# First attention of a decoder layer: another order on TensorE, a gate in two buffers, and z scaled by ScalarE

### Which function is being tuned?

```python
scores = einsum('bhnid,bhnjd->bhnij', qc, kc)              # q and k after rope
decay  = where(causal, exp(G[..., :, None] - G[..., None, :]), 0.0)
y      = einsum('bhnij,bhnjd->bhnid', scores * decay, xc)
rms    = sqrt(mean(square(y), axis=-1) + RMS_EPS)
y      = y / rms * gnorm_w
gate   = hidden_states @ Wg.T
y      = y * (gate * sigmoid(gate))
out    = y.reshape(B, L, H * D) @ Wo.T
```

### What was edited?

TensorE no longer mixes values of group g-1 ahead of the gate's chunk of group g, but behind it, and there follow at once the decay's logarithms and the turned queries of g (before: the queries in the middle of the third chunk). The gate gets two buffers; its tanh and its product come earlier in the lists of ScalarE and VectorE, and the product that makes z later. The mean of squares is folded into the scale of the squares, with EPS added on GpSimd. z is scaled by ScalarE, one instruction for each head, in groups 0 to 6; GpSimd scales only the last one. The two small splits of the context and the router on VectorE come one group later.

```diff
-    q_t, gate, decay, prob, square, z = (sb(s, [P, WIDE]) for s in (...))
+    q_t, decay, prob, z = (sb(s, [P, WIDE]) for s in ("q_t", "decay", "prob", "z"))
+    gate = sb("gate", [P, 2, WIDE])
+    squares = prob_t
...
         def gate_tanh(g):
             act.wait_ge(pe_chunk, chunk_done("gate", g))
-            if g >= 1:
-                act.wait_ge(dve_z, g)
-            act.activation(gate[:, :], bank("gate", g), ACT.Tanh, scale=0.5).then_inc(act_tanh, 1)
+            if g >= 2:
+                act.wait_ge(dve_z, g - 1)
+            act.activation(gate[:, g % 2, :], bank("gate", g), ACT.Tanh, scale=0.5).then_inc(act_tanh, 1)
...
-                squared = act.activation(square[:, cols], ps_y[:, cols], ACT.Square, accum_out=ssq[:, h:h + 1])
+                squared = act.activation(squares[:, cols], ps_y[:, cols], ACT.Square, scale=P ** -0.5, accum_out=ssq[:, h:h + 1])
             squared.then_inc(act_square, 1)
-            act.wait_ge(act_square, g + 1)
-            act.activation(mean_square[:, :], ssq[:, :], ACT.Identity, bias=eps[:, :], scale=1.0 / P).then_inc(act_mean, 1)
+        def scale_z(g):
+            act.wait_ge(pool_rms, g + 1)
+            act.wait_ge(dve_z, g + 1)
+            for h in range(HPG):
+                cols = slice(h * P, (h + 1) * P)
+                scaled = act.activation(z[:, cols], z[:, cols], ACT.Copy, scale=inverse_rms[:, h:h + 1])
+            scaled.then_inc(z_scaled, 1)
...
                 high_z(g - 2)
+            high_due(position + 1)
+            gate_tanh(g)
             if g >= 1:
                 square_y(g - 1)
-            high_due(position + 1)
+            store_q_turned(g)
             if g >= 1:
                 exp_decay(g)
-            gate_tanh(g)
-            store_q_turned(g)
             high_due(position + 2)
             if g == 0:
                 exp_decay(0)
+            else:
+                scale_z(g - 1)
...
                 low_z(g - 2)
-            if g >= 1:
-                apply_gate(g - 1)
             low_due(position + 1)
...
-            low_due(position + 2, 0)
-            make_gate(g)
+                low_due(position + 2, 0)
+                make_gate(0)
+            else:
+                make_gate(g)
+                low_due(position + 2, 0)
+                apply_gate(g - 1)
             low_due(position + 2, 1)
...
-        def normalise_z(g):
+        def invert_rms(g):
-            pool.wait_ge(act_mean, g + 1)
-            pool.wait_ge(*((pool_z, g) if g else (pool_const, 3)))
+            pool.wait_ge(act_square, g + 1)
+            pool.tensor_scalar(mean_square[:, :], ssq[:, :], EPS, None, ALU.add).then_inc(pool_mean, 1)
+            pool.wait_ge(pool_mean, g + 1)
+            pool.wait_ge(*((z_scaled, g) if g else (pool_const, 3)))
             pool.tensor_tensor(inverse_rms[:, :], mean_square[:, :], minus_half[:, :], ALU.pow).then_inc(pool_rms, 1)
-            pool.wait_ge(pool_rms, g + 1)
-            pool.wait_ge(dve_z, g + 1)
-            pool.tensor_tensor(heads(z[:, :]), heads(z[:, :]), per_head(inverse_rms[:, :]), ALU.mult).then_inc(pool_z, 1)
+        def scale_last_z():
+            pool.wait_ge(pool_rms, NG)
+            pool.wait_ge(dve_z, NG)
+            pool.tensor_tensor(heads(z[:, :]), heads(z[:, :]), per_head(inverse_rms[:, :]), ALU.mult).then_inc(z_scaled, 1)
...
-            if g >= 1:
-                mix_values(g - 1)
             if g >= 2:
                 turn_z(g - 2)
             project("gate", g)
...
             else:
+                mix_values(g - 1)
                 decay_logs(g)
-            (project if g < 2 else project_out)(*THIRD[g], amid={KH: lambda: turn_q(g)})
+                turn_q(g)
+            (project if g < 2 else project_out)(*THIRD[g], amid={} if g else {KH: lambda: turn_q(g)})
```

More of the change, by code:

```diff
@@ L169, in build @@
     tok_q, tok_k = sb("tok_q", [P, WIDE]), sb("tok_k", [P, WIDE])
-    q_t, gate, decay, prob, square, z = (sb(s, [P, WIDE]) for s in ("q_t", "gate", "decay", "prob", "square", "z"))
+    q_t, decay, prob, z = (sb(s, [P, WIDE]) for s in ("q_t", "decay", "prob", "z"))
+    gate = sb("gate", [P, 2, WIDE])
     ssq, mean_square, inverse_rms, minus_half = (sb(s, [P, HPG]) for s in ("ssq", "mean_square", "inverse_rms", "minus_half"))
@@ L212, in build @@
         sem(s) for s in ("act_tanh", "dve_gate", "pe_decay", "act_decay", "pe_score", "dve_prob", "pe_y"))
-    act_square, act_mean, pool_rms, dve_z, pool_z, pe_tz, act_zt, dve_zt = (
-        sem(s) for s in ("act_square", "act_mean", "pool_rms", "dve_z", "pool_z", "pe_tz", "act_zt", "dve_zt"))
+    act_square, pool_mean, pool_rms, dve_z, z_scaled, pe_tz, act_zt, dve_zt = (
+        sem(s) for s in ("act_square", "pool_mean", "pool_rms", "dve_z", "z_scaled", "pe_tz", "act_zt", "dve_zt"))
     act_ctx, dve_ctx, bar_ready, h_added = sem("act_ctx"), sem("dve_ctx"), sem("bar_ready"), sem("h_added")
@@ L674, in make_gate @@
             dve.wait_ge(act_tanh, g + 1)
-            dve.scalar_tensor_tensor(out=gate[:, :], in0=gate[:, :], scalar=1.0, in1=bank("gate", g), op0=ALU.add,
+            dve.scalar_tensor_tensor(out=gate[:, g % 2, :], in0=gate[:, g % 2, :], scalar=1.0, in1=bank("gate", g), op0=ALU.add,
                                      op1=ALU.mult).then_inc(dve_gate, 1)
@@ L682, in apply_gate @@
                 dve.wait_ge(pe_tz, g)
-            dve.tensor_tensor(z[:, :], ps_y[:, :], gate[:, :], ALU.mult).then_inc(dve_z, 1)
+            dve.tensor_tensor(z[:, :], ps_y[:, :], gate[:, g % 2, :], ALU.mult).then_inc(dve_z, 1)
         def low_z(g):
@@ L837, in _ @@
                 dve.tensor_copy(cum3[:, :], ps_y[0:3 * NH, 0:P]).then_inc(cum_ready, 1)
-            low_due(position + 2, 0)
-            make_gate(g)
+                low_due(position + 2, 0)
[4 more added lines that the diff above has]
+                apply_gate(g - 1)
             low_due(position + 2, 1)
             position += 3
-            if g == 3:
+            if g == 4:
                 dve.wait_ge(act_ctx, 1)
@@ L845, in _ @@
                                   ALU.subtract).then_inc(dve_ctx, 1)
-            if g == 4:
+            if g == 5:
                 dve.wait_ge(act_router, 1)
@@ L973, in _ @@
             if g >= 1:
-                normalise_z(g - 1)
-        normalise_z(NG - 1)
+                invert_rms(g - 1)
+        invert_rms(NG - 1)
+        scale_last_z()
         pool.wait_ge(bar_ready, 1)
@@ L1132, in turn_z @@
         def turn_z(g):
-            pe.wait_ge(pool_z, g + 1)
+            pe.wait_ge(z_scaled, g + 1)
             pe.wait_ge(*{0: (act_tk, 2), NG - 1: (act_xtk, 1)}.get(g, (act_tq, g + 2)))
```

### What did one profiled run look like?

How to read it: one execution, slowest core, us unless ns; L and a number is a source line. 1 busy time by engine, 2 the same in 40 slices (tenths; PEclk the granted TensorE clock), 3 DMA queues, 4 the chain that set the end, 5 groups by cost and what they waited for, 6 DMA issues and landing times.

```text
span 296.6 us, 4254 instructions; the slowest of 8 cores (294.0 to 296.6 us)
## 1 busy us (share of the span) xinstructions
PE 280.9 (95%) x1403; PEld 223.0 (75%) x1411; DVE 271.4 (91%) x414; ACT 237.5 (80%) x446; POOL 51.9 (17%) x44
## 2 busy tenths in 40 slices
PE   6778899999999999999899999999999998989996
PEld 2456677777777878777688888888888876768885
DVE  2489799999999999998999989989999998999992
ACT  3389699779779788995999998987987786867840
POOL 1041016415235145050002101101101000000000
PEclk9979799999999999999999999999999999999999
DMA  6999999999969888989889999999987963899101
GB/s 156 275 352 338 348 328 345 333 341 323 325 233 283 257 299 281 284 302 296 313 233 303 335 344 336 350 348 317 305 291 272 301 225 133 276 296 323 66 0 35
DMA packets 13414, 82.30 MB, mean 277 GB/s; under 512 B 1744, under 2 KB 2256, under 8 KB 3920
## 3 DMA queue, kind: packets, MB, share of 16 engines
q1 hardware_dynamic: 13392, 82.03, 83.9%
HBM read 81.76 MB, written 0.26 MB: 277 GB/s over the span
## 4 chain that ended last, share of the span: by engine, by line
PE 61%; DVE 27%; DMA 4%; issue 3%; ACT 3%; SPq 1%; DVEq 0%; ACTq 0%
DVE w_low L593 17%; PE ps_proj L120 11%; PE ps_proj L122 11%; PE ps_proj L121 10%; PE ps_out L120 5%; PE ps_out L121 5%; PE ps_out L122 5%; PE ps_turn L1069 4%; DMA raw<-in_v 4%; PE ps_score L1169 2%; PE ps_y L1180 2%; PE ps_y L1129 2%; ACT w_high L316 2%; PE ps_side L1069 1%; PE ps_score L1119 1%
## 5 line engine op out<-in xcount | busy, mean ns | idle before, releaser
L593 DVE TENSOR_TENSOR w_low<-raw,w_high 128x1024 fp32r<-128x1024 f32 x150 | 191.0, 1316 | 8.3 <-ACT w_high L316 8.1
L316 ACT ACTIVATE w_high<-raw 128x1024 fp32r<-128x1024 f32 x150 | 149.6, 1062 | 10.8 <-DMA raw<-in_k 3.6
L120 PE MATMUL ps_proj<-w_high,xt_high 128*128 128x512 f32 x152 | 67.1, 441 | 5.6 <-DVE w_low L593 3.3
L122 PE MATMUL ps_proj<-w_high,xt_low 128*128 128x512 f32 x152 | 61.3, 403 | 0.0
L121 PE MATMUL ps_proj<-w_low,xt_high 128*128 128x512 f32 x152 | 61.3, 403 | 0.0
L120 PEld LDWEIGHTS ps_proj<-w_high,xt_high 128*128 128x128 f32 x152 | 29.6, 195 | 16.0 <-DVE w_low L593 6.3
L122 PEld LDWEIGHTS ps_proj<-w_high,xt_low 128*128 128x128 f32 x152 | 29.7, 195 | 6.9
L121 PEld LDWEIGHTS ps_proj<-w_low,xt_high 128*128 128x128 f32 x152 | 29.7, 195 | 6.8 <-issue 1.7
L120 PE MATMUL ps_out<-w_high,left_high 128*128 128x512 f32 x76 | 32.3, 425 | 1.3 <-DVE left_low L753 0.9
L121 PE MATMUL ps_out<-w_low,left_high 128*128 128x512 f32 x76 | 30.1, 395 | 0.0
L122 PE MATMUL ps_out<-w_high,left_low 128*128 128x512 f32 x76 | 30.0, 395 | 0.0
(11 more groups left out here) (196 smaller groups left out, 412.4 us busy)
## 6 DMA issues: line engine op xcount, KB each, us to landing
raw<-in_gu SPq DMA_DIRECT2D x10, 1024.0 KB, 5.7
raw<-in_q SPq DMA_DIRECT2D x8, 1024.0 KB, 14.7
raw<-in_gate SPq DMA_DIRECT2D x8, 1024.0 KB, 13.7
raw<-in_o SPq DMA_DIRECT2D x8, 1024.0 KB, 8.2
raw<-in_xk SPq DMA_DIRECT2D x8, 1024.0 KB, 6.5
raw<-in_xv SPq DMA_DIRECT2D x8, 1024.0 KB, 7.2
raw<-in_xq SPq DMA_DIRECT2D x8, 1024.0 KB, 8.3
raw<-in_xo SPq DMA_DIRECT2D x8, 1024.0 KB, 7.4
```

What stands on the lines that cost most here:

```text
L120: pe.matmul(out, lh, rh, start=first, stop=False)
L122: return pe.matmul(out, ll, rh, start=False, stop=last)
L316: act.activation(w_high[:, c % SPLIT, half(h), :], raw[:, c % RAW, half(h), :], ACT.Copy).then_inc(act_high, 1)
L593: dve.tensor_tensor(w_low[:, c % SPLIT, half(h), :], raw[:, c % RAW, half(h), :], w_high[:, c % SPLIT, half(h), :].bitcast(F32), ALU.subtr ...
```

### How long did it take before?

| | before |
|---|---|
| time, median of 3 runs | 298.07 us (297.65 to 298.12) |
| profiled execution | 298.39 us; span of its slowest core 296.6 us (cores 294.0 to 296.6) |
| busy, whole span | PE 280.9, DVE 271.4, ACT 237.5, POOL 51.9 us |
| chain that ended last | PE 61%, DVE 27%, DMA 4%, issue 3%, ACT 3% |
| L593, `w_low` on DVE | x150, 191.0 us busy, mean 1316 ns |
| L316, `w_high` on ACT | x150, 149.6 us busy, mean 1062 ns |

### What did the forecast say?

The prediction took VectorE and TensorE, both full in the first attention, as the bound. Gains of 0.8 + 0.2 + 0.6 + 0.7 = 2.3 us, less 0.4 for new waits, gave 296.2 us, range 294.0 to 298.4.

### What happened to the run time?

The kernel needs nearly the same time, 0.24% less.

The changed kernel takes 0.9976 of the time of before (95% interval 0.9967 to 0.9985): undisturbed executions at 296.88 to 297.73 us against a median of 298.17 us, so 0.7 us are gained, not 1.9.

What follows compares the result with a forecast made beforehand.

Steps and rivals of the forecast that it cites:

- TensorE and VectorE both full, at about 11.4 us a group: First attention, 76 to 122 us: VectorE busy all 46.0 us, TensorE 45.7; a group takes about 11.4 us on either.
- little of VectorE's relief can reach the end: Whole kernel: little of VectorE's gain, about 5.6 us, shortens the time, because TensorE stands right behind it.
- 0.8 us a group of relief for VectorE: First attention: GpSimd's product on z slows the `w_low` beside it, costing VectorE some 0.8 us a group; seven of eight go.
- 0.8 us in the early groups: From 25 to 76 us: 0.8 us gained of the 3.3 us that TensorE idles there.
- the way to the other side: First attention: TensorE waits at earlier turned queries some 0.4 us in seven groups, ScalarE delays high parts; about 300 us.
- The 0.4 us that the prediction took off for new waits: Early groups: 0.4 us lost, as turned queries are wanted a third of a chunk earlier than before.
- 0.6 us behind the last group: From 122 to 165 us: 0.6 us gained of TensorE's 1.35 idle, VectorE arriving with a lead at its `w_low` chain.
- ScalarE should hold: First attention: ScalarE takes about 1 us a group more, gives up 0.3, and had about 1.7 us free.
- 0.7 us for the one block on TensorE: First attention: mix, decay and turned queries together save one change of matmul kind, 0.1 us a group, 0.7 in all.
- 0.2 us from 76 to 122 us: Middle of the first attention: 0.2 us gained of the 0.3 us that TensorE idles there.

### Why was the prediction right and wrong?

The prediction was 296.2 us, 1.9 us under before; measured are 0.7 us (ratio 0.9976, interval 0.9967 to 0.9985). The direction was right, the size was not: two terms of the sum came out as losses, one at half its size, and the largest gain stood in the term that had been put smallest.

**The main cause of what was measured.** Two groups of the first attention took longer than the rest, since VectorE, which was full, also had to split the context and the router: 11.98 and 11.73 us, from one group's scores to the next. In the changed kernel they take 11.38 and 11.39. The groups shorten when two parts of the change come together: z scaled by ScalarE, so that VectorE has time to spare, and the splits one group later, so that it doesn't wait for ScalarE. With the later splits alone the kernel took 1.0006 of before. With z on ScalarE alone, in the order of before, it also took 1.0006, and VectorE idled 1.72 us ahead of the context's split. With both, still in the order of before, it took 0.9972, no slower than the full change. With the new order and the later splits but z on GpSimd, the two groups with the splits took 12.60 and 12.29 us, since GpSimd's product on z then stretched the splits too (that of the context from 0.68 to 1.53 us).

**TensorE and VectorE both full, at about 11.4 us a group: right.** The plain groups took 11.45 us before and take 11.39 now, and TensorE has no idle time from 76 to 122 us. It was also right that little of VectorE's relief can reach the end.

**0.8 us a group of relief for VectorE: right for the product on z, wrong for the group.** Where only the scaling moved to ScalarE, VectorE needed 10.6 us a group, 0.8 less than 11.43. In the full change it needs 11.18: the product that makes z had stood beside GpSimd's sum of the rotated queries, it now stands later, and a `w_low` that begins there takes 1.86 us instead of 1.21. The prediction looked at which collision goes, not at which one the new order makes. In the new order the product costs VectorE's plain groups nothing any more: with z on GpSimd VectorE needs 11.16 us there, as it is GpSimd that waits.

**0.8 us in the early groups, of TensorE's 3.3 us of idle time up to 76 us: this step failed.** Groups 1 and 2 together took 24.19 us before and 24.32 after. In group 2 the turned z waits for ScalarE, which scales z of group 0 and stores v and the turned keys ahead of it; TensorE's matmuls stand 1.01 us apart there, where 0.23 is usual. With that one scaling back on GpSimd, group 2 took 12.13 us instead of 12.22, with TensorE waiting for GpSimd, for z and for the rotated queries. A wait at the turned queries was the way to the other side that the prediction named, 0.4 us in each of seven groups. In the changed kernel it does not show in group 2 (TensorE starts them 0.22 us behind the matmul before); with z of group 0 on GpSimd it is 0.48 us, in this one group. With TensorE's order of before and z on ScalarE, group 2 took 11.45 us: the scaling alone wins 0.65 us there, and the new order loses it again and 0.12 more. The 0.4 us that the prediction took off for new waits was half of that.

**0.6 us behind the last group, since the chain runs there through VectorE's `w_low` and VectorE would arrive with a lead: this step failed too, and the sign was wrong.** VectorE did arrive with a lead, and it then stood still for 1.51 us, waiting for ScalarE, which had 1.33 us of scaling ahead of a table load and two high parts. From the last scores to the last product on z it took 7.28 us instead of 6.92. With the scaling of that one group back on GpSimd it took 6.91, and VectorE still idled 0.89 us, now behind TensorE's turned z: even with ScalarE free the lead wins nothing. In the kernel before, too, the chain goes from TensorE's mix and turned z over ScalarE's squares (1.14 us at 124.19) to the product on z, and only then through `w_low`. "ScalarE should hold" was an argument from its mean load (39.0 of 46.0 us busy); it holds in the middle groups and not where other work joins its list.

**0.7 us for the one block on TensorE, 0.1 us a group for one change between kinds of matmul: mis-sized.** It measured 0.06 us a group (11.45 to 11.39), about 0.3 in the five groups where it can be read, less than what the same order loses in group 2. In the trace of before the first wide matmul behind a small block costs 0.32 us to the next start instead of 0.23, so 0.1 was not far off for one change; the block saved less.

**0.2 us from 76 to 122 us: far too small.** The prediction took it from the sum of TensorE's idle time in that stretch, 0.27 us, and did not see the long groups; the longer of the two lies across its edge, and the two together gave 0.94 us, of which 0.1 is the block's.

So the gains were 0.94 us in the two long groups and 0.21 in groups 3, 6 and 7, the losses 0.13 in groups 1 and 2 and 0.36 behind the last scores: 0.66 us, against 0.7 measured.

### What carries over to other kernels?

When work leaves GpSimd to relieve VectorE, look at what each remaining GpSimd instruction will stand beside in the new order. VectorE instructions with an input from PSUM are good neighbours and two-input splits in SBUF are bad ones. An engine's mean load says nothing of the places where a table load or another phase joins its list; read the waits at the first and the last group by themselves. A change of several parts should be tried part by part: here two of its parts gave all of the gain, and the largest edit, the new order on TensorE, gave 0.06 us a group and lost it again in group 2.

### What did the runs show of the hardware?

VectorE and GpSimd kept each other waiting, mostly by whole instructions, and it went to whichever began first. A `w_low` (two SBUF inputs) that began during the sum of the rotated queries took 1.86 us, one that began 0.1 us behind the start of the product on z, in the kernel before, took 2.06, a free one 1.21. The other way round, GpSimd's product on z took 1.89 us when a `w_low` had begun first and 1.08 when it began first itself, and its sum on 4 numbers a partition 0.95 us against 0.22 in the last group, where VectorE was at the product that makes z. Instructions of VectorE with one input from PSUM stayed at 0.67 to 0.75 us beside GpSimd's work.

Not every GpSimd instruction held a `w_low` up. The power -0.5 on 4 numbers a partition (`inverse_rms`) took 2.01 us when a `w_low` had begun 0.14 us ahead of it (92.47 us, before) and 1.04 in the changed kernel (104.62 us); but a `w_low` that began 0.35 us behind its start there, at 104.97, took 1.21 us, as a free one.

The Trainium skill says in "SBUF — State Buffer", section "SBUF: two separate sides", that a VectorE instruction with two SBUF inputs and a GpSimd instruction that reads SBUF take a shared port as an exclusive lock, so that the one that starts second waits for the first to end. These traces agree for the sum and the product on 512 columns: the sum of rotated queries ended at 102.23 us, and the `w_low` begun at 101.45 grew by 0.65 us and ended 1.08 us behind it. They do not agree for the power on 4 numbers, beside which the `w_low` at 104.97 did not wait; there the measurement decides.
